# A two-layer attention and mixture-of-experts kernel: gate columns, tile offsets, first slots and last additions put in another order

## The chip, the cores and the metric

The kernel runs on one core of one Trainium2 chip. The metric is the device time of one execution in microseconds (us). Two times appear here: that of unprofiled runs, and that of one profiled execution, whose records give all the rows below.

## The reference

Two layers work on x, 2 batches of 512 rows of 128 numbers. A context of 2 batches of 32 rows of 96 numbers feeds the attentions. Each of the four steps adds to x:

```python
x = x + xattn0(layernorm(x), ctx)      # one head of 128, 32 keys
x = x + ffn0(layernorm(x))             # a recurrence over 2 batches, then tanh
x = x + xattn1(layernorm(x), ctx)      # 16 heads of 64, softmax over 32 keys, output weights w_o, bias b_o
x = x + ffn1(layernorm(x))             # mixture of 8 experts, the best 2 of them for each row
```

The last step is the one that the change is about:

```python
gate = softmax(flat_x @ w_gate.T)                 # 1024 rows x 8 experts
topk_scores, topk_idx = top_k(gate, 2)
h = gelu(x @ W1[e] + b1[e]); y = h @ W2[e] + b2[e]  # 128 -> 512 -> 128, for the chosen experts e
out = sum over the two chosen experts of score * y
```

## The kernel before

A batch of 512 rows lies as 128 partitions by 4 tiles (T = 4), so 8 tiles in all. Each engine has its program written out by hand, in order, with semaphores between them; nothing is planned by a program, so the order of the lines is the order of each engine's queue.

The second attention (from line 710) works tile by tile: `scores1` on TensorE (PE), `max1`, `shift1`, `sum1` and `reciprocal1` on VectorE (DVE), `exp1` on ScalarE (ACT), the product with the reciprocal on GpSimd (POOL, line 351), `turn1` (a transposition on PE, recorded at line 563), a copy on ACT (line 403), `attend1` on PE (line 727), and `add1` on DVE (line 1058). `attend1` makes 136 columns: 8 of them are the logits of the experts, 128 the new rows. All products of PE are recorded at line 560 and all its transpositions at line 563, since two helpers issue them.

Then each row is given a place among slots. A slot is 128 rows of one expert, and there are 23 (`SLOTS`), as many as the worst case wants. `pick` (line 1099) ranks the experts of each row on DVE, `ranks` (line 739) counts on PE how many rows stand ahead in the same expert, `take_rank` (line 1113) reads that count and splits it into whole tiles and a row in the tile, `lay_tiles` (line 1130) finds the first tile of each expert, and `mark_tiles` (line 1138) adds the two into `tile_at` and compares with the 23 slots. Row marks (`row_hot`, 16 of 128x128 in all) are shared among ACT, POOL and DVE (lines 525, 363, 1126). PE multiplies row marks by tile marks (`order`), which gives the list `fetch`, and POOL gathers the rows of each slot from a table in DRAM (line 379).

The slots then run through PE, DVE and ACT. For slot n: `normalize_slots` (DVE), `turn_slots` (PE, waits for it), `take_xgT` (DVE copies the turned rows), `stage_w1` (DVE copies the expert's first weights, after it has read the expert's number), `product1` (PE), four Gelus (ACT), `product2` (PE), `take_y` (DVE, times the row's gate weight). The gate weights are made by `take_weights`, `split_weights` and `mark_parts` on DVE, `shares` on PE and `read_weights` on DVE; `both` and `second_biases` bring in the second biases.

The results of the first 19 slots are scattered back to DRAM by POOL (line 388), which issues them between the gathers, twelve slots behind (`AHEAD`). When all have landed, SP (line 304) and ACT (line 553) each read two blocks of 512 rows back: one block for each batch and each choice. The last four slots are given back by PE (`give_back`), into two banks. The last additions put it together:

```python
            for b in range(B):
                dve.wait_ge(summed, b + 1)
                v.tensor_tensor(x[:, b], by_tile(bank(SUM_BANKS[b])), x[:, b], ALU.add).then_inc(first_added, 1)
            for b in range(B):
                for k in range(TOP):
                    dve.wait_ge(back_in[TOP * b + k], 16)
```

Behind them SP writes each batch out (line 308).

Of the kernel before, what the change touches and what calls it, by code (L numbers as in the profile page):

```python
# [7 lines left out]
I32 = mybir.dt.int32  # L8
# [4 lines left out]
P = 128  # L13
# [47 lines left out]
def two_layers(nc, i, out):  # L61

    ctx = ExitStack()
    with ctx:
# [109 lines left out]
        begin = sb("begin", [P, B * TOP * T, E])  # L174
        begin_at = sb("begin_at", [P, B, TOP, T])
        tile_at = sb("tile_at", [P, B, TOP, T])
# [82 lines left out]
        first_added, row_by_act, normal_ready = sem("first_added"), sem("row_by_act"), sem("normal_ready")  # L259
# [135 lines left out]
        def _(act):  # L395
# [142 lines left out]
            for n in range(SLOTS):  # L538
                if n == 1:
                    act.wait_ge(both_psum, 1)  # L540
                    copy(bothT[:, :], bank(3)[0:B * T * E, 0:P]).then_inc(bothT_ready, 1)
# [16 lines left out]
        def _(pe):  # L558
# [168 lines left out]
            def attend1(t):  # L727
                pe.wait_ge(p1T_ready, t + 1)
# [154 lines left out]
            turn_slots(1)  # L883
            for j in range(SLOTS + 1):
                if j < SLOTS:
                    product1(j)
                if j == 0:
                    turn_both()
                    shares()
                if j == 1:  # L890
                    second_biases()
                if j + 2 < SLOTS:
                    turn_slots(j + 2)
                if j >= 1:
                    product2(j - 1)
                if j - 2 >= BY_DMA:
# [5 lines left out]
        def _(dve):  # L902
# [210 lines left out]
            def take_rank(b):  # L1113

                r = bank((4, 5)[b])[:, 0:T * E].rearrange("p (t e) -> p t e", e=E)
                dve.wait_ge(rank_psum, b + 1)
                done(v.tensor_tensor(place[:, b], picked[:, b], r.unsqueeze(1).to_broadcast([P, TOP, T, E]), ALU.mult))
                with nc.allow_low_precision(reason="whole numbers under 2**24"):
                    done(v.tensor_reduce(rank[:, b], place[:, b], X, ALU.add))
                done(v.tensor_scalar(whole[:, b], rank[:, b], -P, None, ALU.bitwise_and))  # L1120
                return v.tensor_tensor(minus_row[:, b], whole[:, b], rank[:, b], ALU.subtract)
# [272 lines left out]
```

## Time and profile before

| | |
|---|---|
| unprofiled runs | 145.35, 145.74, 150.77 us; median 145.74 |
| the profiled execution | 144.92 us |
| its span of records | 143.1 us, 3052 instructions |
| mean granted clock of TensorE | 0.984 of full speed |
| TensorE (PE) busy | 125.3 us, 88% |
| VectorE (DVE) busy | 94.6 us, 66% |
| GpSimd (POOL) busy | 70.7 us, 49% |
| ScalarE (ACT) busy | 62.4 us, 44% |

The span goes from the first to the last record of the execution; 1.8 us of the time lie around it. Busy shares are means over the whole span: the stages have different limits. A time in a row counts from the span's start. Matmuls are pipelined and their ends are modelled, so the distance from one start to the next says more of their cost than the duration does. A wait for several semaphores is put down to the one that came last.

### The profile page before, as it was taken

To read this page: it belongs to the slowest core of one execution; us is meant where nothing else is said; L and a number is where in the kernel's file an instruction comes from. 1 tells how busy PE (TensorE), PEld (TensorE's weight loads), DVE (VectorE), ACT (ScalarE), POOL (GpSimd) and SP (SyncE) were. 2 spreads that over 40 slices of the span, in tenths; PEclk is the share of its full clock that TensorE was granted. 3 is DMA by queue.
4 is the path that set the end of the run, shared out by engine and by line. 5 is a ranking of instruction groups with operands and counts; after the bars stand their busy time and mean duration, and the time that the engine had idled before them with its cause. 6 is when DMAs were issued, how large, how long until landed. Compare 5 with 4: busy or idle time off the path is not lost.

```text
span 143.1 us, 3052 instructions
## 1 busy us (share of the span) xinstructions
PE 125.3 (88%) x900; PEld 100.7 (70%) x900; DVE 94.6 (66%) x308; ACT 62.4 (44%) x175; POOL 70.7 (49%) x83
## 2 busy tenths in 40 slices
PE   6998999999999998898771389999999999999930
PEld 2663897645777585786330376999999999999920
DVE  6697775625469999987777832666677776620082
ACT  1202244724627645468924033655556655543000
POOL 0142126000032775494967777877787877771000
PEclk9999999999999999999999779999999999999998
DMA  5999989991030000002202122111122222112603
GB/s 88 369 295 357 235 321 431 364 323 46 0 121 30 0 0 0 2 5 74 76 1 55 42 55 60 56 49 47 48 46 38 55 37 50 54 42 83 230 0 149
DMA packets 7680, 15.51 MB, mean 108 GB/s; under 512 B 1134, under 2 KB 4590, under 8 KB 7408
## 3 DMA queue, kind: packets, MB, share of 16 engines
q1 hardware_dynamic: 5312, 10.99, 22.5%
q0 software_dynamic: 1344, 2.58, 7.9%
q10 hardware_dynamic: 1008, 1.73, 3.8%
q8 instruction: 8, 0.13, 0.4%
q14 instruction: 8, 0.07, 0.1%
HBM read 12.15 MB, written 3.35 MB: 108 GB/s over the span
## 4 chain that ended last, share of the span: by engine, by line
PE 62%; DVE 19%; POOL 8%; issue 6%; DVEq 1%; ACT 0%; POOLq 0%
PE psum L560 58%; PE psum L563 5%; POOL row_hot L363 4%; POOL probs L351 2%; DVE small L1035 2%; DVEq L1238 1%; DVE stats L914 1%; DVE shifted L1042 1%; DVE rows L1299 1%; DVE small L1047 1%; DVE small L1051 1%; DVE v_band L951 1%; POOL rows L358 1%; POOL rows L330 1%; DVE xg L1246 1%
## 5 line engine op out<-in xcount | busy, mean ns | idle before, releaser
L547 ACT ACTIVATE hT<-psum,setup 128x128 f32<-128x128 f32 x92 | 26.2, 368 | 28.1 <-PE psum L560 28.1
L379 POOL DMA_INDIRECT xg<-table,fetch x23 | 22.8, 991 | 7.9 <-issue 5.8
L560 PE MATMUL psum<-xgT,w_now 128*128 128x128 f32 x184 | 25.4, 282 | 0.5 <-DVE xgT L1253 0.5
L560 PE MATMUL psum<-w,hT 128*128 x184 | 24.3, 275 | 0.0
L560 PEld LDWEIGHTS psum<-xgT,w_now 128*128 128x128 f32 x184 | 23.2, 198 | 0.9 <-DVE xgT L1253 0.9
L388 POOL DMA_INDIRECT returned<-y_out,dest x19 | 19.9, 1048 | 5.8 <-issue 4.6
L560 PEld LDWEIGHTS psum<-w,hT 128*128 128x128 f32 x184 | 22.4, 192 | 0.0
L1259 DVE TENSOR_SCALAR y_out<-psum,row_weight 128x128 f32<-128x128 f32 x23 | 8.1, 350 | 18.4 <-PE psum L560 18.2
L329 POOL TENSOR_SCALAR var_eps<-rows 128x4 f32<-128x4 f32 x7 | 1.8, 256 | 32.0 <-DVE rows L917 32.0
L560 PE MATMUL psum<-zeros 128*128 128x512 f16 x54 | 15.2, 424 | 1.2 <-DVE zeros L934 1.2
L1241 DVE COPY w_now<-w 128x512 f32 x23 | 10.0, 434 | 2.9 <-issue 2.3
L563 PE MATMUL psum<-setup,xg 128*128 128x128 f32 x23 | 6.6, 287 | 5.4 <-DVE xg L1246 5.4
L351 POOL TENSOR_TENSOR probs<-shifted,small 128x512 f32<-128x512 f32 x8 | 8.4, 1051 | 5.3 <-DVE small L1051 3.8
L560 PEld LDWEIGHTS psum<-val,probs1T 128*128 128x128 f32 x64 | 7.9, 190 | 4.0 <-ACT probs1T L403 4.0
L560 PE MATMUL psum<-val,probs1T 128*128 128x136 f32 x64 | 9.4, 290 | 1.4 <-ACT probs1T L403 1.4
L560 PE MATMUL psum<-key,xT 128*128 128x32 f32 (+1 forms) x32 | 10.0, 441 | 0.5 <-DVE bias L955 0.4
L560 PEld LDWEIGHTS psum<-zeros 128*128 128x128 f16 x54 | 5.5, 110 | 6.9 <-issue 2.2
L563 PEld LDWEIGHTS psum<-setup,xg 128*128 128x128 f32 x23 | 3.3, 144 | 6.8 <-DVE xg L1246 6.0
L1246 DVE TENSOR_SCALAR xg<-xg 128x128 f32<-128x128 f32 x23 | 8.1, 355 | 0.0
L403 ACT ACTIVATE probs1T<-psum 128x512 f32<-128x512 f32 x8 | 4.8, 597 | 7.6 <-PE psum L563 7.6
L560 PE MATMUL psum<-y_out,late 128*128 128x128 f32 x64 | 7.6, 275 | 0.0
L560 PE MATMUL psum<-xT,gate_T 128*128 128x512 f32 x16 | 7.5, 601 | 0.0
(174 smaller groups left out, 219.7 us busy)
## 6 DMA issues: line engine op xcount, KB each, us to landing
w<-in_w SPq DMA_DIRECT2D x2, 2048.0 KB, 11.8
returned<-nothing SPq DMA_DIRECT2D x1, 1024.0 KB, 10.6
table<-rows SPq DMA_DIRECT2D x2, 260.0 KB, 3.4
xT<-in_xT ACTq DMA_DIRECT2D x2, 256.0 KB, 5.6
late<-in_x SPq DMA_DIRECT2D x2, 256.0 KB, 5.1
gate_T<-in_gate_T ACTq DMA_DIRECT2D x1, 512.0 KB, 9.8
wq<-in_wq SPq DMA_DIRECT2D x1, 512.0 KB, 10.6
wo1T<-in_wo1T SPq DMA_DIRECT2D x1, 512.0 KB, 11.0
```

What stands on the lines that cost most here:

```text
L351: pool.tensor_tensor(probs1[:, t % 2], shifted1[:, t % 3], small1[:, 2, t % 3, :].unsqueeze(2).to_broadcast([P, H, J]), ALU.mult).then_inc ...
L363: last = pool.tensor_scalar(row_hot[:, b, k, t, :], minus_lane[:, :], minus_row[:, b, k, t:t + 1], value[:, b, k, t:t + 1], ALU.is_equal, ...
L379: pool.indirect_dma_start(out=xg[:, j, :], out_offset=None, in_=table, in_offset=bass.IndirectOffsetOnAxis(ap=fetch[:, j:j + 1], axis=0)). ...
L388: pool.indirect_dma_start(out=returned, out_offset=bass.IndirectOffsetOnAxis(ap=dest[:, n:n + 1], axis=0), in_=y_out[:, n, :], in_offset=N ...
L403: return nc.scalar.activation(o, x, ACT.Copy)
L547: nc.scalar.activation(hT[:, n % 3, c, :], bank((5, 7)[n % 2])[:, P * c:P * c + P], ACT.Gelu, bias=b1[:, bass.ds(which, 1), c]).then_inc(g ...
L560: return nc.tensor.matmul(o, lhsT, rhs, start=start, stop=stop, skip_group_check=True)
L563: return nc.tensor.transpose(o, x, ident[0:k, 0:k])
L1035: v.tensor_reduce(small1[:, 0, t % 3, :], bank(SCORE_BANKS[t % 4]).rearrange("p (h j) -> p h j", j=J), X, ALU.max).then_inc(max1_done, 1)
L1241: v.tensor_copy(w1_now[:, n % 3, :], w1[:, bass.ds(which[n], 1), :].rearrange("d e f -> d (e f)")).then_inc(w1_ready, 1)
L1246: v.tensor_scalar(xg[:, n, 0:D], xg[:, n, 0:D], xg[:, n, D:D + 1], xg[:, n, D + 1:D + 2], ALU.subtract, ALU.mult).then_inc(normal_ready, 1)
L1259: v.tensor_scalar(y_out[:, n, :], bank(n % 2)[:, 0:D], row_weight[:, n:n + 1], 1.0 / UNIT, ALU.mult, ALU.mult).then_inc(y_ready, 1)
```

## The change

Five edits, on PE, DVE and ACT.

1. `attend1` multiplies the eight gate columns first, ahead of the wait for the turned probabilities, and then the four products of the probabilities.
2. `take_rank` stays for batch 0 (`take_first_rank`). For batch 1, and for the tile offsets of both, `take_places` adds the first tile of each expert to the ranks of all rows, picks the chosen experts' sums, and splits them; `mark_tiles` loses its three first steps, and stands ahead of the wait for `row_ready`.
3. Slots on DVE: probabilities, slot 0, the weighed choice and the turned copy of slot 0 come ahead of the gate weights, and slots 1 and 2 are woven among their steps. The weights' reading moves behind the copy of slot 2.
4. Slots on PE: `product1(0)` needs one turn ahead of it instead of two; `turn_both` and `shares` move from behind the first product 1 to behind the first product 2, `second_biases` one step later. ACT's copy of `bothT` moves from ahead of slot 1 to ahead of slot 2.
5. The last additions: for each batch the two returned blocks are added first and PE's sum last.

```diff
             def attend1(t):
-                pe.wait_ge(p1T_ready, t + 1)
...
                 o = bank(ATTEND_BANKS[t])
+                mm(o[:, 0:E], xT[:, t // T, P * (t % T):P * (t % T) + P], wgT[:, :], stop=False)
+                pe.wait_ge(p1T_ready, t + 1)
                 for k in range(KC):
-                    mm(o[:, 0:WIDE], probs1T[:, t % 2, k, :], val1[:, t // T, k, :], start=(k == 0), stop=False)
-                mm(o[:, 0:E], xT[:, t // T, P * (t % T):P * (t % T) + P], wgT[:, :], start=False).then_inc(o1_step, 1)
-
+                    last = mm(o[:, 0:WIDE], probs1T[:, t % 2, k, :], val1[:, t // T, k, :], start=False, stop=(k == KC - 1))
+                last.then_inc(o1_step, 1)
...
             turn_slots(0)
-            turn_slots(1)
             for j in range(SLOTS + 1):
                 if j < SLOTS:
                     product1(j)
-                if j == 0:
-                    turn_both()
-                    shares()
-                if j == 1:
-                    second_biases()
-                if j + 2 < SLOTS:
+                if j < 2:
+                    turn_slots(j + 1)
+                elif j + 2 < SLOTS:
                     turn_slots(j + 2)
                 if j >= 1:
                     product2(j - 1)
+                if j == 1:
+                    turn_both()
+                    shares()
+                    turn_slots(3)
+                if j == 2:
+                    second_biases()
...
+            def take_places():
+
+                dve.wait_ge(rank_psum, B)
+                done(v.tensor_tensor(slot_of[:, :], psum[:, 4:6, 0:T * E].rearrange("p b (t e) -> p b t e", e=E),
+                                     starts[:, 0:E].unsqueeze(1).unsqueeze(1).to_broadcast([P, B, T, E]), ALU.add))
+                for b in range(B):
+                    last = v.tensor_tensor(begin[:, b], picked[:, b], slot_of[:, b].unsqueeze(1).to_broadcast([P, TOP, T, E]),
+                                           ALU.mult)
+                done(last)
+                with nc.allow_low_precision(reason="whole numbers under 2**24"):
+                    done(v.tensor_reduce(begin_at[:, :], begin[:, :], X, ALU.add))
+                done(v.tensor_scalar(tile_at[:, :], begin_at[:, :], -P, None, ALU.bitwise_and))
+                v.tensor_tensor(minus_row[:, 1], tile_at[:, 1], begin_at[:, 1], ALU.subtract).then_inc(row_ready, 1)
...
             def mark_tiles():
 
-                done(v.tensor_tensor(begin[:, :, :], picked[:, :].rearrange("p b k t e -> p (b k t) e"),
-                                     starts[:, 0:E].unsqueeze(1).to_broadcast([P, B * TOP * T, E]), ALU.mult))
-                done(v.tensor_reduce(begin_at[:, :].rearrange("p b k t -> p (b k t)"), begin[:, :, :], X, ALU.add))
-                done(v.tensor_tensor(tile_at[:, :], begin_at[:, :], whole[:, :], ALU.add))
...
             lay_tiles()
-            take_rank(1).then_inc(row_ready, 1)
+            take_places()
+            mark_tiles()
             dve.wait_ge(row_ready, B)
-            mark_tiles()
             mark_rows()
...
             stage_w1(0)
+            take_probs()
+            normalize_slots(0)
+            weigh_choice()
+            take_xgT(0)
             take_weights()
-            split_weights()
-            normalize_slots(0)
-            mark_parts()
-            take_xgT(0)
             normalize_slots(1)
             stage_w1(1)
-            for n in range(2, FIRST_ROWS):
+            take_xgT(1)
+            split_weights()
+            normalize_slots(2)
+            stage_w1(2)
+            mark_parts()
+            for n in range(3, FIRST_ROWS):
                 normalize_slots(n)
-            read_weights()
             for j in range(SLOTS + 1):
-                if j + 1 < SLOTS:
+                if 1 <= j < SLOTS - 1:
                     take_xgT(j + 1)
-                if j + 2 < SLOTS:
+                if 1 <= j < SLOTS - 2:
                     stage_w1(j + 2)
+                if j == 1:
+                    read_weights()
...
             for b in range(B):
-                dve.wait_ge(summed, b + 1)
-                v.tensor_tensor(x[:, b], by_tile(bank(SUM_BANKS[b])), x[:, b], ALU.add).then_inc(first_added, 1)
-            for b in range(B):
                 for k in range(TOP):
                     dve.wait_ge(back_in[TOP * b + k], 16)
-                    if k == 0:
-                        dve.wait_ge(first_added, b + 1)
-                    else:
-                        dve.wait_ge(half_added, b + 1)
-                    v.tensor_tensor((x, xn)[k][:, b], by_tile(back[:, k, b]), x[:, b], ALU.add).then_inc(
-                        (half_added, res_ready)[k], 1)
+                    if k > 0:
+                        dve.wait_ge(half_added, TOP * b + k)
+                    v.tensor_tensor(x[:, b], by_tile(back[:, k, b]), x[:, b], ALU.add).then_inc(half_added, 1)
+                dve.wait_ge(half_added, TOP * (b + 1))
+                dve.wait_ge(summed, b + 1)
+                v.tensor_tensor(xn[:, b], by_tile(bank(SUM_BANKS[b])), x[:, b], ALU.add).then_inc(res_ready, 1)
```

Of the old `take_weights` the first three steps became `take_probs`, the weighing and its sum `both` became `weigh_choice`; what is left are the reduction to `weight` and the first step of `split_weights`.

## Rows read from the trace of the kernel before

**Rows 1.** The chain of waits, pieces in order of time: start, length, what.
```profile
124.61 12.52 PE psum L560 x112
...
139.94 0.69 DVE xn L1299
```

**Rows 2.** The tile xg, whole span: durations in ns, first and last start, landing.
```profile
L379 POOL DMA_INDIRECT xg<-table,fetch x23: 940/969/1241, 74.1 to 116.6; - x23
L1246 DVE TENSOR_SCALAR xg<-xg x23: 332/339/539, 79.1 to 122.0; 128x128 f32<-128x128 f32 x23
...
DMA to landing us min/median/max: 2.4/2.7/3.6
```

**Rows 3.** Timeline of GpSimd's scatters: start, length, then [idle before <-releaser].
```profile
114.80 1.52 POOL L388 DMA_INDIRECT returned<-y_out,dest  x1 [0.30 <-DVE y_out L1259]
...
128.25 0.98 POOL L388 DMA_INDIRECT returned<-y_out,dest  x1 [0.30 <-issue]
```

**Rows 4.** Timeline of all engines, first slots.
```profile
74.06 1.23 POOL L379 DMA_INDIRECT xg<-table,fetch  x1 [1.23 <-DVE fetch L1155]
...
76.95 0.36 DVE L1178 TENSOR_TENSOR weigh<-picked,g_prob 128x64 f32<-128x64 f32 x2
...
79.06 0.34 DVE L1246 TENSOR_SCALAR xg<-xg 128x128 f32<-128x128 f32 x1
...
81.45 1.91 PE L560 MATMUL psum<-xgT,w_now 128*128 128x128 f32 x8
...
88.90 1.06 PE L560 MATMUL psum<-xgT,w_now 128*128 128x128 f32 x8
...
90.80 1.06 PE L560 MATMUL psum<-xgT,w_now 128*128 128x128 f32 x8
```

**Rows 5.** The tile late: the blocks read back by SP and ACT, and landing.
```profile
L304 SPq DMA_DIRECT2D late<-returned x2: 339/386/434, 130.4 to 130.8; - x2
L553 ACTq DMA_DIRECT2D late<-returned x2: 353/404/455, 130.5 to 130.9; - x2
...
DMA to landing us min/median/max: 3.0/3.6/4.2
```

**Rows 6.** Timeline of VectorE's last additions.
```profile
136.26 0.69 DVE L1291 TENSOR_TENSOR rows<-psum,rows 128x512 f32<-128x512 f32 x1 [2.33 <-PE psum L560]
...
138.54 0.69 DVE L1299 TENSOR_TENSOR xn<-late,rows 128x512 f32<-128x512 f32 x1
139.15 0.69 DVE L1299 TENSOR_TENSOR rows<-late,rows 128x512 f32<-128x512 f32 x1
```

**Rows 7.** Timeline of the last tiles of the second attention.
```profile
62.20 0.99 PEld L560 LDWEIGHTS psum<-val,probs1T 128*128 128x128 f32 x8 [0.18 <-ACT probs1T L403]
...
63.23 0.28 PE L560 MATMUL psum<-wgT,xT 128*128 128x8 f32 x2
...
63.37 0.63 PE L563 MATMUL psum<-setup,probs 128*128 128x128 f32 x4
...
65.09 0.30 DVE L1058 TENSOR_TENSOR rows<-psum,rows 128x136 f32<-128x136 f32 x1 [0.90 <-PE psum L560]
```

**Rows 8.** Windows: length, busy of PE, PEld, DVE, ACT, POOL; then PEclk, DMA share, GB/s.
```profile
50.00:60.00 10.00, 8.63 (x62) 6.79 (x61) 9.83 (x29) 4.87 (x9) 6.17 (x6) 1.00 0.00 1
81.00:82.00 1.00, 0.82 (x4) 0.82 (x5) 0.97 (x4) 0.00 (x0) 0.69 (x2) 0.50 0.28 50
```

**Rows 9.** Timeline of places, tile marks and row marks, 69 to 73 us.
```profile
69.41 3.42 POOL L363 TENSOR_SCALAR row_hot<-minus_lane,minus_row,setup 128x128 f16<-128x128 f16 x4
69.46 0.22 DVE L1117 TENSOR_TENSOR place<-picked,psum 128x64 f32<-128x64 f32 x1
...
70.27 0.19 DVE L1121 TENSOR_TENSOR minus_row<-whole,rank 128x8 f32<-128x8 int32 x1
...
71.47 0.54 DVE L1144 TENSOR_TENSOR tile_hot<-setup,tile_at 128x368 f16<-128x368 f32 x1
...
71.93 0.98 DVE L1126 TENSOR_SCALAR row_hot<-minus_lane,minus_row,setup 128x128 f16<-128x128 f16 x4
...
72.97 0.35 PE L560 MATMUL psum<-tile_hot,row_hot 128*128 128x23 f16 x8 [0.54 <-POOL row_hot L363]
```

More of the change, by code:

```diff
@@ L173, in two_layers @@
         starts = sb("starts", [P, E + 1])
-        begin = sb("begin", [P, B * TOP * T, E])
-        begin_at = sb("begin_at", [P, B, TOP, T])
-        tile_at = sb("tile_at", [P, B, TOP, T])
+        slot_of = sb("slot_of", [P, B, T, E])
+        begin = sb("begin", [P, B, TOP, T, E])
+        begin_at = sb("begin_at", [P, B, TOP, T], I32)
+        tile_at = sb("tile_at", [P, B, TOP, T], I32)
         row_hot = sb("row_hot", [P, B, TOP, T, P], F16)
@@ L538, in _ @@
             for n in range(SLOTS):
-                if n == 1:
+                if n == 2:
                     act.wait_ge(both_psum, 1)
@@ L1111, in pick, with take_first_rank @@
                 return last
[L1113 to L1117, printed above, removed]
+            def take_first_rank():
+                r = bank(4)[:, 0:T * E].rearrange("p (t e) -> p t e", e=E)
+                dve.wait_ge(rank_psum, 1)
+                done(v.tensor_tensor(place[:, 0], picked[:, 0], r.unsqueeze(1).to_broadcast([P, TOP, T, E]), ALU.mult))
                 with nc.allow_low_precision(reason="whole numbers under 2**24"):
-                    done(v.tensor_reduce(rank[:, b], place[:, b], X, ALU.add))
-                done(v.tensor_scalar(whole[:, b], rank[:, b], -P, None, ALU.bitwise_and))
-                return v.tensor_tensor(minus_row[:, b], whole[:, b], rank[:, b], ALU.subtract)
+                    done(v.tensor_reduce(rank[:, 0], place[:, 0], X, ALU.add))
+                done(v.tensor_scalar(whole[:, 0], rank[:, 0], -P, None, ALU.bitwise_and))
+                v.tensor_tensor(minus_row[:, 0], whole[:, 0], rank[:, 0], ALU.subtract).then_inc(row_ready, 1)
+            def take_places():
[10 more added lines that the diff above has]
+                v.tensor_tensor(minus_row[:, 1], tile_at[:, 1], begin_at[:, 1], ALU.subtract).then_inc(row_ready, 1)
             def mark_rows():
@@ L1169, in shift_logits, with take_probs @@
                 v.tensor_tensor(g_shift[:, :], g_shift[:, :], wide(moments[:, :, :, 1], E), ALU.mult).then_inc(gexp_arg, 1)
-            def take_weights():
+            def take_probs():
                 dve.wait_ge(gexp_ready, 1)
@@ L1176, in take_weights, with weigh_choice @@
                 done(v.tensor_tensor(g_prob[:, :], g_prob[:, :], wide(g_small[:, 2], E), ALU.mult))
+            def weigh_choice():
                 for b in range(B):
@@ L1181, in take_weights @@
                 v.tensor_tensor(both[:, :], weigh[:, :, 0], weigh[:, :, 1], ALU.add).then_inc(both_ready, 1)
+            def take_weights():
                 done(v.tensor_reduce(weight[:, :], weigh[:, :], X, ALU.add))
+                done(v.tensor_tensor(part[:, 0, :], weight[:, :].rearrange("p b k t -> p (b k t)"), share, ALU.mult))
             def split_weights():
-                done(v.tensor_tensor(part[:, 0, :], weight[:, :].rearrange("p b k t -> p (b k t)"), share, ALU.mult))
                 for c in range(PIECES):
@@ L1222, in _ @@
             add1(T + 2)
-            take_rank(0).then_inc(row_ready, 1)
+            take_first_rank()
             add1(T + 3)
```

2 lines of the change are left out of this document (1 added, 1 removed).

## The prediction

> **What bounds the kernel now.** I read the busy shares first, then the chain of waits, then the timeline at the four places that the diff touches. TensorE is busy 88% of the span, and the chain's last long piece is TensorE, to 137.13 us, with VectorE's additions behind it [rows 1]. That alone suggests that every microsecond taken out ahead of TensorE's slots is a microsecond of the end. GpSimd's queue says otherwise. From its first gather at 74.06 us [rows 2] to its last scatter at 128.25 us [rows 3] it issues 23 gathers and 19 scatters, 1.32 us from one to the next, and what lies between two of them is nearly always 0.30 us of issue, which is no wait for a result. A gather and a scatter take 2.6 us, a slot on TensorE 1.9 us (88.90 to 90.80 [rows 4]). So GpSimd runs at its own pace and is late rather than early. The last scatter lands about 2.2 us after its issue; SP and ScalarE then issue four reads from 130.4 us on, and these take 3.0 to 4.2 us [rows 5]. The returned rows are all in SBUF at 130.9 + 4.2 = 135.1 us, 2 us before TensorE ends. Two chains end close together, and now TensorE's is the later. After it come the two sums and then four additions in a row on VectorE that need nothing more from TensorE [rows 6].
>
> **The gate columns ahead (attend1).** The multiply by the gate weights costs TensorE 0.14 us (63.23 to 63.37 [rows 7]). Moving it ahead of the wait for the turned probabilities helps only where TensorE waits there and where its result is then what is late. Tiles 0 to 4 lie beside a VectorE that is busy 9.83 of 10 us [rows 8], so they give nothing. For tile 5 the weight load sat idle 0.18 us before 62.20; the gate multiply fits there but for some 0.02, and every later step of TensorE up to the last tile comes 0.12 us sooner. VectorE had waited 0.90 us for tile 6 [rows 7], so the ranks of batch 0, and GpSimd's row marks that start on them, come 0.12 us sooner too. Bounds: 0 and 0.18. The gate multiply now also stands behind the wait for its bank, but on an in-order queue that wait held up everything behind it before as well.
>
> **Ranks and tile offsets merged.** Before, VectorE does place, rank, whole, minus_row, begin, begin_at, tile_at and tile_hot from 69.46 on; minus_row starts after 0.81, in three steps of 0.27, tile_hot after 2.01 [rows 9]. After, it is slot_of, two halves of begin, begin_at, tile_at, then minus_row and tile_hot. By rows: slot_of and tile_at 0.27 each, the two halves as the two weigh products 0.39 [rows 4], begin_at 0.34 (a third of the 1.01 between the end of minus_row and tile_hot [rows 9]). Minus_row starts after 1.27, 0.46 later than now, and tile_hot after 1.47, 0.54 sooner. VectorE's own row marks (0.98 us from 71.93) end that much sooner too. Who is last? GpSimd's four row marks from 69.41 end at 72.83, and TensorE's last order products start at 72.97 behind them [rows 9]. GpSimd wants minus_row of batch 1 only after two of the four, at 71.1, and it is there at 70.8. So the 0.54 is worth nothing by itself, as GpSimd hides it; the fetch list comes 0.12 us sooner by the first edit. Bounds: 0, and 0.4 lost if minus_row came so late that GpSimd or ScalarE, which marks two rows from it, waits.
>
> **First rows turned ahead of the gate weights.** The first gather is issued at 74.06, and its rows land 2.7 us later (the median), at about 76.8 [rows 2]. But they are normalized only at 79.06, as ten small VectorE steps from 76.95 on stand ahead (2.11 us, 0.21 each), and the first product starts at 81.45, after both turns [rows 4]. After, all of it 0.12 sooner: probabilities divided till 76.8, slot 0 normalized at 76.85, turned at about 77.25, copied behind three weigh steps at 77.75, product 1 of slot 0 at about 78.1: 3.4 us sooner, since it no longer waits for the second turn. Not all of that survives. VectorE then has take_weights, slot 1, its w1 copy and the copy of its turn ahead of the second product: about 80.0, where TensorE has been free since 79.1. Five split steps (1.05), slot 2, its w1 copy and the product of parts put the shares at about 83.2, with TensorE idle 0.5 and 0.7 us on the way. Product 1 of slot 2 starts at about 84.3 instead of 88.90 [rows 4], but the 1.8 us of second_biases now come behind it, and one turn of 0.1 has been done ahead: 4.6 - 1.8 + 0.1 = 2.9 us off TensorE's end. Behind the waits of mark_parts and read_weights on VectorE's queue stand the copies of later turns; that is why those stalls are counted.
>
> TensorE's clock stands at 1.2 GHz, a granted 0.50, between 81 and 82 us [rows 8], after some 5 us in which the engine did one turn; product 1 of slot 0 took 1.91 us there, that of slot 2 1.06 [rows 4]. After the change the products start at 78.1, before that idle time is over, so I take the full clock. If it falls all the same, about 3 us of products at half speed cost 1.5 to 2 of the 2.9 us, and 0.9 is left.
>
> The gathers limit TensorE on the other side. The last is issued at 116.6 and lands at 119.3, slot 22 is normalized at 122.0 now [rows 2] and would be at 119.1: a wait of 0.2, four slots ahead of its use. So TensorE ends near 137.13 - 2.9 = 134.2.
>
> **Landed blocks first.** The sums start at 136.26 and 0.9 later, and the last of the four additions starts at 139.94 and takes 0.69: done at 140.63 [rows 1, 6]. After, a batch's two returned blocks are added first and its sum last; six additions in all, as before. Start to start is 0.79 where one needs the other (139.15 to 139.94) and 0.61 where not (138.54 to 139.15) [rows 1, 6]. With TensorE done, the landing is what is late, and with it GpSimd's queue, which moves by 0.12 only. The second block of batch 0 is SP's second read: 130.8 and, between the median 3.6 and the longest 4.2, 3.9 [rows 5], so 134.7 - 0.1 = 134.6. Its addition 134.65, the sum of batch 0 135.43, first block of batch 1 136.04, second 136.82 (landed 135.0), sum 137.60, done 138.29. Saved: 2.34 us. The output of batch 0 leaves beside it, as now.
>
> **The sum.** 0.12 from the front, 2.22 from the tail, and of TensorE's 2.9 us only what makes the sums early enough: that of batch 0 is wanted at 135.43 and would be there at 136.26 - 2.9 = 133.4. Span 143.1 - 2.3 = 140.8; the profiled execution 144.92 - 2.34 = 142.6. The timed runs lie above it, 145.35 and 145.74 for the two that agree, so my forecast is 145.55 - 2.34 = 143.2 us, 1.6% less.
>
> **Rivals.**
> A. GpSimd's queue changes its own length. A gather or scatter that runs beside one of VectorE's big copies can take longer: the scatter at 114.80, beside a token mark, took 1.52 us, the last one 0.98 [rows 3]. VectorE's schedule shifts by some 2.8 us against GpSimd's. One such meeting less gives 0.54 more, 142.7 us; two more take 1.1 away, 144.3 us. The phases look random: 0.10 for 0.5 or more shorter, 0.05 for clearly longer. The Trainium skill, SBUF — State Buffer, "Who interferes with whom", says that VectorE in a two-port mode and GpSimd lock each other out of a shared port pair for a whole instruction. By that rule each w1 copy that now falls among the first gathers could hold one back for up to its own length, which is against this change; the long scatter agrees with the rule.
> B. TensorE stays last: the first slots gain less than 0.8 us, since a wait for the parts or for an expert's number takes the place of the one removed. With no gain at all the tail is 136.26, 136.87, 137.66, 138.45, done 139.14: 1.5 saved, 144.0 us. Against it: the first gather lies landed for over 2 us. 0.07.
> C. Slower: TensorE works in short bursts between 77 and 84 us, its clock falls as now and stays at 1.2 GHz in the slots behind. Each us of products then costs one more. To lose what the tail gives, TensorE has to end 1.5 us later than now, so 4.4 us of products must run slow beyond what I count; with 8 us it is 147 us. Against it: the slots run back to back from there on, and by 88.90 the clock was full again now. 0.03.
> D. The gate edit does nothing, as VectorE binds: 0.12 less, inside my forecast.
>
> **How the numbers follow.** Forecast 0.75 (D in it), A 0.15, B 0.07, C 0.03. A measurement here can tell about 2%, 2.9 us, from no change. Over 2% faster needs A's shorter queue and a little scatter of the runs: 0.13; slower by 2% is C: 0.02; within 0.85. The range takes in A and B: 142.1 to 144.4.
>
> **What would show it.** Right: the first product near 78 us at the full clock, product 1 of slot 2 near 84.3, TensorE's end near 134, GpSimd's last scatter still near 128.1, minus_row of batch 1 0.3 later, tile_hot 0.7 sooner, the fetch list 0.1 sooner, and of VectorE's last six additions the second waiting for a DMA, the last ending near 138.3. I am wrong if the last scatter moves by over 0.5 us, or if VectorE waits for TensorE in the last additions.

## The result, and the profile after

The changed kernel takes 144.87 us in the median of 20 runs, the kernel before 145.74 us. The ratio is 0.9925, with a 95% interval of 0.9904 to 0.9947. By the ratio it is 0.75% or 1.1 us faster (by the medians 0.9), under half of the 2.34 us that I had summed, and above my range (142.1 to 144.4 us). In a second session the same kernel stood at 0.9886 (0.9855 to 0.9917).

The first thing to see is in no profile but in the list of times. Of 20 runs of the kernel before, one took 150.77 us and the others lie between 145.35 and 146.37 (standard deviation 0.29); those of the changed kernel lie between 143.67 and 146.77 (0.87, and 0.55 without its four slowest, 146.10 and up). A run over 1.5% above the fastest of its kernel counts as slow and enters no ratio; here these are the 150.77 and those four. With or without them the changed kernel spreads more. So what ends it varies from run to run, and one profile shows one throw of it. This one took 145.08 us, with a span of 143.2.

The chain of waits of the changed kernel, in order of time (start, length, what), shows what took TensorE's place in [rows 1]:

```profile
128.85 3.50 DMA returned<-y_out,dest
...
132.36 0.34 SPq L305
...
132.75 4.40 DMA late<-returned
...
137.17 0.70 DVE rows L1319
...
137.90 0.69 DVE xn L1322
```

The last scatter is issued 0.6 us later than in [rows 3], and then lands 3.50 us after its issue, where 2.2 were summed. The read behind it takes 4.40, where 3.9 were summed. The tile late (issues, then landing min/median/max), against [rows 5]:

```profile
L305 SPq DMA_DIRECT2D late<-returned x2: 341/387/433, 132.4 to 132.7; - x2
L554 ACTq DMA_DIRECT2D late<-returned x2: 378/417/456, 132.4 to 132.8; - x2
...
DMA to landing us min/median/max: 3.5/4.1/4.7
```

TensorE's last group of give-backs and VectorE's last additions, against [rows 6]:

```profile
131.43 3.74 PE L561 MATMUL psum<-y_out,late 128*128 128x128 f32 x32
135.92 0.69 DVE L1319 TENSOR_TENSOR rows<-late,rows 128x512 f32<-128x512 f32 x1 [3.94 <-DMA late<-returned]
137.17 0.69 DVE L1319 TENSOR_TENSOR rows<-late,rows 128x512 f32<-128x512 f32 x1 [0.56 <-DMA late<-returned]
137.90 0.69 DVE L1322 TENSOR_TENSOR xn<-psum,rows 128x512 f32<-128x512 f32 x1
...
140.02 0.69 DVE L1322 TENSOR_TENSOR xn<-psum,rows 128x512 f32<-128x512 f32 x1
```

TensorE ends at 131.43 + 3.74 = 135.17, 2 us sooner than before. But VectorE has waited 3.94 us for a DMA, and all six additions stand behind that wait. The last ends at 140.02 + 0.69 = 140.71, against 140.63 before.

The front, GpSimd's row marks, tile marks and the first gather, against [rows 4] and [rows 9]:

```profile
69.23 1.68 POOL L364 TENSOR_SCALAR row_hot<-minus_lane,minus_row,setup 128x128 f16<-128x128 f16 x2
...
70.97 0.17 DVE L1138 TENSOR_TENSOR minus_row<-tile_at,begin_at 128x8 f32<-128x8 int32 x1
71.06 0.53 DVE L1157 TENSOR_TENSOR tile_hot<-setup,tile_at 128x368 f16<-128x368 f32 x1
...
71.24 1.95 POOL L364 TENSOR_SCALAR row_hot<-minus_lane,minus_row,setup 128x128 f16<-128x128 f16 x2 [0.33 <-DVE minus_row L1138]
...
73.33 0.35 PE L561 MATMUL psum<-tile_hot,row_hot 128*128 128x23 f16 x8 [1.32 <-POOL row_hot L364]
...
74.41 1.23 POOL L380 DMA_INDIRECT xg<-table,fetch  x1 [1.23 <-DVE fetch L1168]
```

GpSimd waits 0.33 us for minus_row of batch 1, and its last two marks take 1.95 us instead of 1.7. The first gather comes 0.35 us later, not 0.12 sooner.

The first slots, against [rows 4]:

```profile
77.31 0.35 DVE L1265 TENSOR_SCALAR xg<-xg 128x128 f32<-128x128 f32 x1
...
78.44 1.16 PE L561 MATMUL psum<-xgT,w_now 128*128 128x128 f32 x8 [0.40 <-DVE xgT L1272]
...
84.71 1.11 PE L561 MATMUL psum<-xgT,w_now 128*128 128x128 f32 x8
...
88.66 1.16 PE L561 MATMUL psum<-xgT,w_now 128*128 128x128 f32 x8
```

This edit does what was said: the first product starts 3.0 us sooner, product 1 of slot 2 at 84.71 (84.3 was summed), and of slot 3 at 88.66 instead of 90.80. That is 2.1 us: second_biases, which now stand between these two products 1, put them 3.95 us apart where two others lie 1.90 apart, so they cost 2.05 us and not 1.8, and the front is 0.35 later.

### The profile page after: what moved, and what is told of

Its sections match the earlier page's. It is cut to its first block, busy times and chain, and to the rows that moved or that the text cites. A ratio compares the mean times of both kernels' runs of the same rounds, so it can differ in the third digit from the quotient of the medians.

```text
span 143.2 us, 3047 instructions
## 1 busy us (share of the span) xinstructions
PE 126.6 (88%) x900; PEld 101.0 (71%) x900; DVE 94.5 (66%) x307; ACT 62.8 (44%) x175; POOL 71.1 (50%) x83
## 3 DMA queue, kind: packets, MB, share of 16 engines
q10 hardware_dynamic: 1008, 1.73, 3.9%
## 4 chain that ended last, share of the span: by engine, by line
PE 48%; DVE 23%; POOL 9%; DMA 8%; issue 7%; DVEq 2%; POOLq 1%; ACT 0%; SPq 0%
PE psum L561 44%; PE psum L564 4%; DMA late<-returned 3%; POOL returned L389 3%; DMA xg<-table,fetch 2%; DMA returned<-y_out,dest 2%; POOL probs L352 2%; DVE small L1038 2%; DVE rows L1319 1%; POOL row_hot L364 1%; DVEq L1257 1%; DVE stats L917 1%; DVE shifted L1045 1%; DVE xn L1322 1%; DVE w_now L1260 1%
## 5 line engine op out<-in xcount | busy, mean ns | idle before, releaser
L561 PE MATMUL psum<-xgT,w_now 128*128 128x128 f32 x184 | 24.8, 278 | 1.0 <-DVE xgT L1272 0.9
L561 PEld LDWEIGHTS psum<-xgT,w_now 128*128 128x128 f32 x184 | 22.4, 192 | 2.4 <-DVE xgT L1272 1.6
L561 PE MATMUL psum<-zeros 128*128 128x512 f16 x54 | 16.9, 463 | 1.2 <-DVE zeros L937 1.2
L561 PEld LDWEIGHTS psum<-zeros 128*128 128x128 f16 x54 | 6.0, 117 | 7.8 <-issue 4.0
L561 PEld LDWEIGHTS psum<-y_out,late 128*128 128x128 f32 x64 | 7.4, 192 | 0.0
```

Source lines behind the costliest of these rows:

```text
L561: return nc.tensor.matmul(o, lhsT, rhs, start=start, stop=stop, skip_group_check=True)
```

## The experiments

Each experiment is timed against the kernel before in turns on one chip. The experiments were made in four sessions, each on another chip: tail_alone to old_tail_ranks, after_again to by5, the four whose names begin with warm, and the four whose names begin with ahead. Between sessions only the ratios are compared. The table puts all of them together. "To TensorE's end" is the time from the first gather's issue to TensorE's end in the profile. With it the start of the run falls out: the first gather is issued between 73.4 and 74.7 us over all profiles, and some 0.8 us apart in kernels with the same front.

| kernel | median us | ratio to before (95%) | spread (st. dev.; in brackets without the runs that enter no ratio) | to TensorE's end |
|---|---|---|---|---|
| before | 145.7 | 1 | 0.29 | 63.1 |
| changed | 144.87 | 0.9925 (0.9904 to 0.9947) | 0.87 (0.55) | 60.8 |
| tail_alone | 144.53 | 0.9922 (0.9894 to 0.9949) | 0.32 | 63.2 |
| old_tail | 144.39 | 0.9885 (0.9840 to 0.9929) | 0.77 | 61.7 |
| old_ranks | 144.26 | 0.9884 (0.9844 to 0.9923) | 0.67 | 61.7 |
| old_tail_ranks | 143.48 | 0.9862 (0.9821 to 0.9904) | 0.79 | 60.9 |
| after_again | 143.97 | 0.9886 (0.9855 to 0.9917) | 0.76 (0.54) | 61.0 |
| free_blocks | 143.07 | 0.9827 (0.9804 to 0.9850) | 0.46 | 62.4 |
| by3 | 144.78 | 0.9945 (0.9917 to 0.9974) | 0.72 | 60.3 |
| by5 | 143.58 | 0.9849 (0.9829 to 0.9870) | 0.99 (0.76) | 63.9 |
| warm | 143.24 | 0.9837 (0.9803 to 0.9871) | 0.48 | 60.7 |
| warm_free | 142.97 | 0.9816 (0.9789 to 0.9843) | 0.35 | 61.9 |
| warm_old_tail_ranks | 142.98 | 0.9807 (0.9774 to 0.9841) | 0.61 | 61.6 |
| warm_by5_old_ranks | 143.91 | 0.9863 (0.9830 to 0.9896) | 0.62 | 62.5 |
| ahead_warm_free | 140.95 | 0.9694 (0.9668 to 0.9721) | 0.35 | 60.6 |
| ahead_alone | 144.96 | 0.9930 (0.9898 to 0.9963) | 0.72 (0.66) | 60.6 |
| ahead_warm_old | 142.99 | 0.9813 (0.9785 to 0.9841) | 0.36 | 60.6 |
| ahead_warm_by5 | 143.47 | 0.9856 (0.9829 to 0.9883) | 0.40 | 62.4 |

### Which edit does what

tail_alone is the kernel before with the last additions of the change:

```diff
             for b in range(B):
-                dve.wait_ge(summed, b + 1)
-                v.tensor_tensor(x[:, b], by_tile(bank(SUM_BANKS[b])), x[:, b], ALU.add).then_inc(first_added, 1)
...
+                dve.wait_ge(half_added, TOP * (b + 1))
+                dve.wait_ge(summed, b + 1)
+                v.tensor_tensor(xn[:, b], by_tile(bank(SUM_BANKS[b])), x[:, b], ALU.add).then_inc(res_ready, 1)
```

> The kernel before with only the last additions in the new order. Theory 1 (the landing of the returned blocks is late and varies from run to run; TensorE's end is no longer what counts): TensorE still ends at 137.1 us, so the sum of batch 0 can't come before 136.3 and that of batch 1 not before 137.2. With blocks landed by 135.1 the last addition ends near 139.1, 1.5 us less than before (ratio 0.990); where they land 2 us later, as in the profile of the changed kernel, the six additions start at 135.9 and end near 140.0, 0.6 less. Theory 2 (landing is as before and only the front lost time): 1.5 less in every run, with the small spread of the kernel before.

Measured 0.9922, 1.1 us, with the small spread of 0.32. This lies between the two cases of theory 1 (1.5 and 0.6), and the interval takes in the 1.5 of theory 2 too, so the time decides nothing between them. The tail alone gives all that the whole change gave in its 20 runs. Its additions, against [rows 6]:

```profile
135.68 0.69 DVE L1294 TENSOR_TENSOR rows<-late,rows 128x512 f32<-128x512 f32 x1 [0.43 <-DMA late<-returned]
137.05 0.69 DVE L1297 TENSOR_TENSOR xn<-psum,rows 128x512 f32<-128x512 f32 x1 [0.68 <-PE psum L560]
...
139.52 0.69 DVE L1297 TENSOR_TENSOR xn<-psum,rows 128x512 f32<-128x512 f32 x1
```

Here the landing is hidden but for 0.43 us, and the sum then waits for TensorE. That this steadies the time is likely, but argued from one profile.

old_tail is the changed kernel with the same edit undone.

> The changed kernel with the last additions in the old order (sums first, then the four returned blocks). Theory 1: TensorE ends at 135.2, before the blocks land (135.9 to 137.5 in the changed kernel's profile), so the two sums are added while VectorE waits for the landing, and only four additions of 0.7 follow it: the last ends about 1.4 us sooner than in the changed kernel, near 139.3, ratio to the kernel before near 0.983. Theory 2 (the new order is right wherever blocks land before TensorE ends): slower than the changed kernel, as each sum has to wait for TensorE and four additions follow.

0.9885 (0.9840 to 0.9929) is neither the 0.983 of theory 1 nor the slower time of theory 2, and the interval takes in the changed kernel. Its profile shows one reason: TensorE ended at 136.40, not 135.2, so the sums were late themselves.

```profile
135.54 0.69 DVE L1316 TENSOR_TENSOR rows<-psum,rows 128x512 f32<-128x512 f32 x1 [2.33 <-PE psum L561]
...
139.23 0.69 DVE L1324 TENSOR_TENSOR xn<-late,rows 128x512 f32<-128x512 f32 x1
```

old_ranks undoes take_places and the new mark_tiles, old_tail_ranks that and the tail:

```diff
-            take_places()
-            mark_tiles()
+            take_rank(1).then_inc(row_ready, 1)
             dve.wait_ge(row_ready, B)
+            mark_tiles()
```

> The changed kernel with ranks and tile offsets as before. Theory 1: GpSimd waits no longer for minus_row of batch 1 (0.33 us in the changed kernel), its last row marks end 0.35 us sooner, and the fetch list, GpSimd's whole queue and the end come 0.35 us sooner: ratio to the changed kernel 0.9975. TensorE's warm-up ahead of the slots is at the full clock again. Theory 2 (the merge hides): no difference within 0.1 us.

> The changed kernel with both the old last additions and the old ranks. Theory 1: the two gains add up, 1.4 + 0.35 us under the changed kernel, ratio to the kernel before about 0.980. If the tail order doesn't matter: 0.35 under the changed kernel.

The times (0.9884 and 0.9862) can't show a third of a us. They do show that old_tail_ranks doesn't reach the 0.980 of theory 1, which lies outside its interval. The profiles can tell about the ranks. From the start of minus_row of batch 0 to that of fetch it is 7.86 us in the changed kernel, and 7.85 to 7.89 in all ten profiles with the merge; it is 7.62 us in these two kernels, and 7.60 to 7.62 in all six with the old ranks and the new slots. The merge costs 0.25 us. (With the whole front of the kernel before it was 7.57 in one profile and 7.84 in tail_alone's, where GpSimd's four marks took 3.67 us instead of 3.42: that front varies by itself.)

### Is the landing what is last?

after_again is the changed kernel as a control. free_blocks reads the last blocks from x, early, so that its output leaves out the results of the first 19 slots. SP's half of the edit; ACT's is the same:

```diff
-            sp.wait_ge(y_sent, 16 * BY_DMA)
+            sp.wait_ge(y_psum, 16)
...
-                sp.dma_start(back[:, k, 0], returned[at:at + S, :].rearrange("(p i) d -> p (i d)", i=T)).then_inc(
+                sp.dma_start(back[:, k, 0], i["x"][0].rearrange("(p i) d -> p (i d)", i=T)).then_inc(
```

> The changed kernel once more, as a control beside the three that follow. If its landing is what varies: median ratio to the kernel before near 0.992 again and single times over a range of about 2 us, where the kernel before stays within 1.

> The changed kernel, but the four blocks that are added at the end are read from the kernel's input x and not from the scattered rows, and are read when product 2 of slot 15 is done (so the output lacks the results of the first 19 slots; the scatters still run). Theory 1 (GpSimd's queue and the two landings behind it set the end, and their variation is the spread): TensorE's end at 135.2 us is last, the sums start near 134.3, the last addition ends near 137.2, so 3.5 us less than the changed kernel, and the times lie within 1 us. Theory 2 (TensorE's end, or the front, is what varies and is last): less than 1 us saved, and the same spread of 2 us or more.

after_again stands at 0.9886, and the 0.992 expected lies just outside its interval; its times run from 143.15 to 145.30, as wide as expected.

free_blocks is 0.9 us under its control (0.9827 and 0.9886, intervals that don't meet), not 3.5. By its size that is theory 2's number too (under 1 us); its times lie within 1.3 us of each other, where theory 1 had 1 us and theory 2 had 2 or more. So the landing counts, and TensorE is behind it at once. The profile shows TensorE late, and two reasons. The first is its clock (the second, a gather, comes below). Windows of 2 us (length, busy of PE, PEld, DVE, ACT, POOL, then PEclk) of free_blocks:

```profile
79.00:81.00 2.00, 1.90 (x9) 1.50 (x9) 1.21 (x4) 0.16 (x1) 1.70 (x2) 0.52 0.26 71
81.00:83.00 2.00, 1.72 (x10) 1.72 (x11) 1.44 (x8) 0.98 (x4) 1.39 (x3) 0.62 0.16 33
```

The products 1 of slots 0 and 1 run mostly at half speed there, 1.86 and 1.73 us instead of 1.16. In the changed kernel's profile the same fall came sooner, over the products of zeros, where nobody waits:

```profile
75.00:77.00 2.00, 2.00 (x7) 0.60 (x5) 1.06 (x5) 1.59 (x3) 1.60 (x2) 0.50 0.14 33
77.00:79.00 2.00, 1.43 (x8) 0.71 (x7) 1.82 (x10) 0.15 (x1) 1.49 (x2) 0.92 0.27 56
79.00:81.00 2.00, 1.47 (x13) 1.23 (x12) 1.50 (x7) 1.14 (x4) 1.50 (x2) 1.00 0.19 48
```

The granted clock of every profile without added products, in windows of 2 us, 1.00 being 2.4 GHz and 0.50 being 1.2 GHz:

| kernel | 73:75 | 75:77 | 77:79 | 79:81 | 81:83 | 83:85 | 85:87 |
|---|---|---|---|---|---|---|---|
| before | 1.00 | 1.00 | 1.00 | 0.88 | 0.50 | 0.77 | 1.00 |
| changed | 0.73 | 0.50 | 0.92 | 1.00 | 1.00 | 1.00 | 1.00 |
| tail_alone | 0.89 | 0.50 | 0.76 | 1.00 | 0.60 | 0.55 | 1.00 |
| old_tail | 0.94 | 0.50 | 0.50 | 0.50 | 0.50 | 0.50 | 1.00 |
| old_ranks | 1.00 | 1.00 | 0.82 | 0.50 | 0.50 | 0.50 | 0.97 |
| old_tail_ranks | 1.00 | 1.00 | 1.00 | 0.68 | 0.50 | 0.97 | 1.00 |
| after_again | 0.65 | 0.50 | 0.99 | 1.00 | 1.00 | 1.00 | 1.00 |
| free_blocks | 1.00 | 1.00 | 1.00 | 0.52 | 0.62 | 1.00 | 1.00 |
| by3 | 1.00 | 1.00 | 1.00 | 0.69 | 0.50 | 0.96 | 1.00 |
| by5 | 1.00 | 1.00 | 0.92 | 0.50 | 0.50 | 0.50 | 0.87 |
| ahead_alone | 0.91 | 0.50 | 0.74 | 1.00 | 1.00 | 1.00 | 1.00 |

It falls in each of them: only ahead of the slots in three (changed, after_again, ahead_alone), among the slots' first products in the other eight. The mean clock of a whole run says nothing: over the 20 runs its correlation with the time is -0.04. A fall over zeros lowers it just as a fall over products does. In tail_alone the clock fell twice, at 74.6 and at 81.4 us.

by3 and by5 move the share between GpSimd and TensorE; by5 has 5 here, with more room in `late` and `wq1` laid over `y_out`:

```diff
-BY_TENSOR = 4
+BY_TENSOR = 3
```

> The changed kernel with 3 slots given back by TensorE and 20 by GpSimd instead of 4 and 19. TensorE loses 1.8 us of products, GpSimd gets one more scatter of 1.3 us. Theory 1 (the landing is last): 1.3 us slower than the changed kernel. Theory 2 (TensorE is last): up to 1.8 us faster.

> The changed kernel with 5 slots given back by TensorE and 18 by GpSimd (one early weight tensor shares its memory with the slots' results to make room). TensorE gets 1.8 us more of products and ends near 137.0, GpSimd's last scatter comes 1.3 us sooner. Theory 1: the blocks have landed by about 136.2, TensorE is last again, the last addition ends near 139.2, 1.5 us less than the changed kernel, and the spread shrinks to that of the kernel before. Theory 2: up to 1.8 us slower than the changed kernel.

by3 is 0.0059 above its control, 0.86 us, though TensorE had 1.8 us less to do; by5 is 0.0037 below, 0.5 us, though it had 1.8 us more. The signs are as theory 1 has them, and against TensorE as the only one late; the sizes are less than 1.3 and 1.5, and the interval of by5 overlaps its control's. Against the 20 runs of the changed kernel (0.9925) by3 is only 0.3 us slower. by5's spread did not shrink: its clock fell from 79 to 85.

### Holding the clock

warm adds products of zeros where TensorE waits; warm_free does so to free_blocks, and two more kernels to combinations with the old ranks (with `WARM_ROWS` 2):

```diff
-WARM_CHOICE, WARM_PLACE, WARM_FETCH = 6, 10, 10
+WARM_CHOICE, WARM_PLACE, WARM_FETCH, WARM_ROWS = 6, 10, 18, 5
...
+            stay_busy(WARM_ROWS)
             pe.wait_ge(row_by_act, 2)
...
                 if j < 2:
                     turn_slots(j + 1)
+                    stay_busy(2 - 2 * j)
...
                     turn_both()
+                    stay_busy(3)
                     shares()
```

> The changed kernel with more idle products of zeros on TensorE where it waits: 5 between the order products, 18 instead of 10 behind them, 2 behind the second turn and 3 ahead of the shares. Theory 1a (two things are late by turns: the landing behind GpSimd's queue, and TensorE where its clock falls among the first slots, as it did in 8 of 9 profiles so far): the granted clock is 1.00 from 73 to 87 us, TensorE ends near 135.2 in every run, the slow end of the times goes, median 0.3 to 0.6 us under the changed kernel; the landing still spreads the rest. If the clock has no part: as the changed kernel, or slower where a zero product delays a real one.

> The same idle products in the kernel whose last blocks are read early from the input x (its output lacks the results of the first 19 slots). Both suspects are away: TensorE at the full clock ends at 135.2, the last addition near 137.3. Theory 1a: 140.8 to 141.3 us, 2 us under the kernel with free blocks alone, and times within 0.6 us of each other. If the clock has no part: 143.1 as without them.

> The idle products (2 between the order products) in the changed kernel with the old ranks and the old last additions. Theory 1a: TensorE ends by 135, the sums are added while the blocks land, four additions follow the landing: 142.8 us or less, ratio to the kernel before 0.980 or less. If the order of the last additions doesn't matter: as the warm kernel less 0.25.

> The idle products, the old ranks, and 5 slots given back by TensorE with the new last additions. TensorE ends at about 136.8 at the full clock, the blocks have landed by then, and sum, two additions and sum follow: last addition done near 138.9, about 142.6 us, with the smallest spread of the complete kernels, as TensorE is always last. If the clock falls all the same: 144.

In all four profiles the granted clock is 1.00 from 73 to 87 us; of warm, for instance:

```profile
75.00:77.00 2.00, 2.00 (x11) 0.93 (x10) 1.02 (x5) 1.43 (x2) 1.70 (x2) 1.00 0.15 33
...
81.00:83.00 2.00, 1.74 (x16) 1.55 (x15) 1.51 (x6) 1.25 (x5) 1.39 (x3) 1.00 0.24 42
```

warm stands at 0.9837 (0.9803 to 0.9871), clear of the changed kernel's 0.9925 of 20 runs but not of its second session (0.9886). The size is right or more: 0.7 us by the second session's ratio, 1.3 by the first's. With 6 runs against 20 and 6 this is likely, and not certain; the clock itself is shown. Its times are 143.14 to 144.32, and its spread of 0.48 is no smaller, as far as six runs can tell, than the changed kernel's 0.55.

warm_old_tail_ranks took 142.98 us. That is what its rival expected, warm less 0.25 (142.99), so no gain of the old order of additions is to be seen. warm_by5_old_ranks was expected at 142.6 with the smallest spread and took 143.91 with 0.62, near the 144 of a fallen clock. In its profile the clock did not fall and the last addition was done at 138.34, but that profile is of its fastest run, 142.65 us. What holds the others is open.

warm_free missed its number by 2 us (142.97, not 140.8 to 141.3), though both suspects were away. It is only 0.3 us under warm, with intervals that overlap: with the clock held, the landing taken away alone shows nothing. Its timeline, VectorE and TensorE near 120 us:

```profile
119.59 0.35 DVE L1269 TENSOR_SCALAR xg<-xg 128x128 f32<-128x128 f32 x1 [1.19 <-DMA xg<-table,fetch]
```

```profile
120.19 1.16 PE L562 MATMUL psum<-xgT,w_now 128*128 128x128 f32 x8 [0.74 <-DVE xgT L1276]
```

VectorE waits for the rows of a late gather, and TensorE behind it. The longest such wait is 0.70 us in the changed kernel, 0.98 in after_again, 1.30 in free_blocks, 1.67 in by3. There is none in old_tail, old_ranks and by5, where the slow clock had held TensorE back for 6 us or more. I had put it at 0.2.

Part of that is made early on. The product of parts (`part_hot`), which the change moves from 79.3 to 82.3 us, can hold up a gather that starts beside it. warm_free, and the changed kernel:

```profile
82.21 1.30 DVE L1218 TENSOR_TENSOR part_hot<-tile_hot,piece 128x1104 f16<-128x1104 f16 x1
82.24 2.09 POOL L381 DMA_INDIRECT xg<-table,fetch  x1 [0.30 <-issue]
```

```profile
82.33 1.36 DVE L1214 TENSOR_TENSOR part_hot<-tile_hot,piece 128x1104 f16<-128x1104 f16 x1
82.35 0.94 POOL L380 DMA_INDIRECT xg<-table,fetch  x1 [0.30 <-issue]
```

The gather took 2.1 us in by3, warm_free and warm_old_tail_ranks, and 1.4 to 1.6 in free_blocks, old_ranks and by5. In the first three everything behind it in GpSimd's queue is late: from the first gather to the last scatter it is 55.2 to 55.6 us, one scatter of 1.29 taken off for by3, where the changed kernel has 54.4.

### Gathers sooner

```diff
-AHEAD = 12
+AHEAD = 16
```

Sixteen gathers are issued ahead of the first scatter; the number of instructions, and the last scatter's place in the queue, stay.

> Clock held by idle products, last blocks read from the input x (output without the results of 19 slots), and 16 gathers issued ahead of the first scatter instead of 12. Theory 1b (GpSimd's queue is late in two places: its last gathers hold up TensorE's last slots, its last scatters the returned blocks): no wait for a gather, TensorE ends at 135.2 to 135.5, 1 us sooner than in the profile with 12; median 142.0, 1.0 us under the same kernel with 12 ahead. If the gathers have no part: 143.0 again.

> The changed kernel with 16 gathers ahead of the first scatter instead of 12. The last scatter is where it was. Theory 1b: the waits for late gathers (0.7 to 1.0 us in its profiles) go, but they hit only runs in which TensorE was early, and the landing is last: at most 0.3 us under the changed kernel.

> Old ranks, old last additions, idle products, 16 gathers ahead. Theory 1b: TensorE ends by 135.2, both sums are added before or while the blocks land, four additions follow the second landing: median 142.6, the least of the complete kernels, spread by the landing alone.

> Old ranks, 5 slots given back by TensorE, new last additions, idle products, 16 gathers ahead. TensorE ends at 136.7 and is last, the last addition is done at 138.8: median 142.8, spread below 0.5. If the landing is still last: as the kernel with 12 ahead, 143.9.

ahead_warm_free is 1.8 us under warm_free by the ratios (2.0 by the medians), about twice what I expected of it, and at 140.95 us it meets the sum that warm_free had missed. Its ratio, 0.9694 (0.9668 to 0.9721), is far from all others. No wait for a gather is left in its profile, and from the first gather to TensorE's end it is 60.6 us, 1.3 less than in warm_free's. Not all of this is the edit's: the gather that took 2.09 us in warm_free takes 0.95 here, and no run shows whether that comes of the edit. Where 16 ahead is the only edit (ahead_alone), TensorE's end comes 0.1 to 0.3 us sooner than in the two profiles of the changed kernel. Its last additions:

```profile
133.71 0.69 DVE L1326 TENSOR_TENSOR xn<-psum,rows 128x512 f32<-128x512 f32 x1 [1.00 <-PE psum L562]
...
135.83 0.69 DVE L1326 TENSOR_TENSOR xn<-psum,rows 128x512 f32<-128x512 f32 x1
```

ahead_alone, with the landing and the clock as they were, gains nothing against the changed kernel (0.9930): TensorE's end at 135.32 is good, and VectorE waits 3.76 us for the landing. One suspect taken away leaves the others. ahead_warm_old (0.9813) and warm_old_tail_ranks (0.9807) are the best of the complete kernels, 1.1 to 1.2 points under the changed one in its 20 runs, and the two can't be told apart. The first took 142.99 us and not the 142.6 expected; its spread is 0.36 against 0.61, which five and six runs don't separate. ahead_warm_by5 (0.9856) has a spread of 0.40 but is 0.7 us above its expectation, and I can't name what holds it: in its profile the last addition was done at 138.51, and that profile is of its fastest run, 142.83 us.

No complete kernel with the clock held, 16 gathers ahead and the new order of additions was run, so how much of ahead_warm_free's gain is the landing's, and how much the order's, is not separated.

## Why the prediction was wrong

**What bounds the kernel.** Right in kind: GpSimd's queue with the landing behind it, and not TensorE, sets the end of the changed kernel as long as TensorE is early. In all five profiles of complete kernels with the new order, new slots and four slots given back by TensorE (changed, old_ranks, after_again, warm, ahead_alone), VectorE waits 1.9 to 3.9 us for a landing ahead of its last additions, and never for TensorE behind it. free_blocks, by3 and by5 moved the way that this says, by less than it says.

**The step that failed: the landing.** I took 134.6 and 135.0 us for the returned blocks from one profile in which they lay hidden under TensorE. In the changed kernel's profile the second block came at 137.15, 2.5 us later than summed: 0.7 at the last scatter's issue (128.85, against 128.25 - 0.12), 1.3 for its landing, 0.5 for the read. The last addition ended 2.4 us later than summed (140.71, not 138.29), so this step is the whole miss of that profile. In the five profiles named above the second block came 61.4 to 62.7 us after the first gather, where I had summed 60.7: 0.7 to 2.1 us late, and the gain in time fell short of the sum by 1.2. By the signs that I had named I was wrong as well, as the last scatter moved by 0.6 us, over the 0.5. In the 15 profiles of kernels that read scattered rows back, the longest read took 4.2 to 5.2 us; the one that I used is, with by5's, the shortest. The landing of the last scatters took 2.1 to 2.2 us in 13 of them and 3.2 and 3.5 in two. A change that uncovers a wait pays the wait's average and its spread; I took one sample near its best case.

**The second: TensorE's 2.9 us as a fixed gain.** At the full clock it is 2.3 us (63.1 to 60.8 from the first gather). "Before that idle time is over, so I take the full clock" failed: in the eleven profiles without more products of zeros the clock fell every time, and in eight of them among the first slots. I had priced this case (0.9 us left) but used its price nowhere, as the sum had no need of the rest. It is needed: with old_tail TensorE ended at 136.40 and the sums waited for it.

**The third: the gathers.** The longest wait for one of the last was 0.7 to 1.7 us where TensorE was early, not 0.2. I had moved TensorE against the gathers with their median landing of 2.7, where slot 22's took longer (3.55 in the changed kernel's chain).

**The front.** minus_row of batch 1 starts 1.23 us after slot_of (1.27 summed), and tile_hot 1.32 (1.47). What I got wrong is the hiding: GpSimd wants minus_row when its second mark is done, and it had become sooner by some 0.2 us by shorter first marks (1.60 for two instead of 1.83). So it waits 0.33 us. My bound of 0.4 lost held the case; my value, nothing, did not. The gate columns moved VectorE's addition of tile 6 by 0.03 against that of tile 4 (65.14 - 61.28 = 3.86 us, from 65.09 - 61.20 = 3.89), not by 0.12: nothing that can be told.

**The last additions.** The order was priced against the old order with TensorE last, and never against the old order with TensorE early. Once TensorE ends first, the sums can be added while VectorE waits, and only four additions follow the landing; the new order puts all six behind it. old_tail_ranks's profile shows 138.45 for the last addition that way. By time this is not shown: the intervals of the old-order kernels overlap those of the new order (warm_old_tail_ranks and warm, for one).

**The rivals.** B, TensorE late again, is part of what happened, by the clock and by the gathers and not by the mechanism that I named. A, GpSimd's queue of another length, was not in this kernel's profiles: from the first gather to the last scatter it is 54.19 us before, and 54.44 and 54.35 after. In three of the later kernels it was, with 0.7 to 1.2 us more by the gather beside `part_hot`, a case to which I had given 0.05. C did not come: the granted clock between 85 and 87 us was 0.97 or more in all profiles but by5's (0.87).

## What to carry to other kernels

When a change uncovers something that was hidden, its duration in the old profile is one sample of a spread that nobody had to see; take a pessimistic value, and compare the spread of the run times before and after, which shows such a case where one profile can't (0.29 to 0.55 us here). Where several chains end within 2 us of each other, taking one away shows little (free_blocks 0.9 us, ahead_alone nothing), and all of them together a lot (ahead_warm_free, 2.3 points under the changed kernel, though its output leaves out 19 slots): test the suspects together as well as one by one. An order of additions is priced against what is late: price it with each of the chains late in turn. That the old order is the better one here is argued from profiles; no time shows it.

## What the runs showed of the hardware

- TensorE's granted clock fell to 1.2 GHz around the waits ahead of the slots in each of the eleven profiles without added products of zeros (twice in tail_alone's). The fall began between 73.6 us (after_again) and 80.5 us (before), and it began some 6 us apart in two kernels with the same instructions up to there (before at 80.5, tail_alone at 74.6). With products of zeros in the waits it stayed at 2.4 GHz from 73 to 87 us in seven of seven.
- The landing of the last scatter, 2.1 to 2.2 us after its issue, took 3.2 or 3.5 us in two of 15 profiles. The four reads of 256 KB landed after 3.0 us at the soonest and 5.1 at the latest in the 12 profiles in which they were issued within 0.5 us, and after 2.7 to 5.2 in all 15.
- A gather or scatter of GpSimd beside a large operation of VectorE took 1.1 to 1.6 us instead of 0.95 to 0.98 in every profile, mostly at the same slots, and a gather issued 0.03 us behind the start of `part_hot` took 2.1 us in three. In warm the two starts lie 0.03 apart as well, and there the gather took 0.95 and `part_hot` 1.36 instead of 1.30. The Trainium skill, SBUF — State Buffer, "Who interferes with whom", tells of a port pair that the two lock for a whole instruction; the 1.52 us of the scatter beside a token mark appears again in the changed kernel (1.52 at 112.73), so the meetings were not as random as rival A had them.
